# Moving residual products, norm statistics and maxima, and summing a bias on TensorE, in an 8-item transformer layer

**Trace summary.** One profiled execution on the slowest core, in us unless ns is written; L12 is line 12 of the kernel. 1 busy time (PEld: TensorE's weight loads), 2 busy tenths in 40 slices (PEclk: granted clock), 3 DMA queues, 4 the chain that ended last, 5 costly groups with the idle time before them and its releaser, 6 DMA issues.

```text
span 1308.4 us, 29771 instructions
## 1 busy us (share of the span) xinstructions
PE 1143.4 (87%) x11726; PEld 675.5 (52%) x11726; DVE 897.5 (69%) x2105; ACT 726.9 (56%) x1498; POOL 678.8 (52%) x856
## 2 busy tenths in 40 slices
PE   0535999899989999799998999899998999899887
PEld 0223436474546546384456646385365745375446
DVE  8663667686677766686576866687576866777455
ACT  1221776438563585538664485627764485636771
POOL 5411574518742476517744376616745287525951
PEclk9956999899999999999999999999999999999989
DMA  9495378134953369334893269333882349522010
GB/s 279 114 225 158 112 153 203 61 126 132 223 138 104 103 161 207 85 122 135 188 163 111 87 147 233 99 114 115 178 184 81 104 140 236 134 74 91 14 21 33
DMA packets 126217, 176.28 MB, mean 135 GB/s; under 512 B 11104, under 2 KB 95968, under 8 KB 122976
## 3 DMA queue, kind: packets, MB, share of 16 engines
q1 hardware_dynamic: 103168, 132.43, 35.2%
q0 software_dynamic: 22912, 41.95, 17.4%
HBM read 82.85 MB, written 85.07 MB: 128 GB/s over the span
## 4 chain that ended last, share of the span: by engine, by line
PE 58%; ACT 12%; POOL 10%; DVE 9%; issue 6%; DMA 3%; another core or an unknown queue 1%; SPq 0%; POOLq 0%; ACTq 0%; DVEq 0%
PE bank L1346 7%; PE bank L1143 6%; PE bank L1243 5%; PE bank L1144 5%; PE bank L1146 5%; PE bank L1437 4%; PE bank L1433 4%; PE bank L1434 4%; PE bank L1235 3%; ACT pool L1026 3%; DVE m_sb L748 3%; PE bank L1211 3%; ACT pool L974 2%; POOL pool L494 2%; PE bank L1175 2%
## 5 line engine op out<-in xcount | busy, mean ns | idle before, releaser
L1026 ACT ACTIVATE pool<-bank 128x512 f32<-128x512 f32 x512 | 280.5, 607 | 82.0 <-PE bank L1243 79.9
L748 DVE TENSOR_REDUCE m_sb<-bank 128x2 f32<-128x384 f32 x512 | 259.3, 550 | 82.0 <-PE bank L1251 57.8
L494 POOL TENSOR_SCALAR_AFFINE_SELECT pool<-pool 128x512 f32<-128x512 f32 x256 | 195.3, 764 | 111.9 <-ACT pool L1026 111.3
L433 POOL TENSOR_TENSOR rs<-ve,neghalf 128x1 f32<-128x1 f32 x64 | 36.7, 574 | 302.1 <-DVE ve L822 302.1
L1346 PE MATMUL bank<-pool,v_a 128*32 128x256 f32 (+2 forms) x2560 | 155.7, 335 | 11.5 <-POOL pool L499 8.7
L1235 PE MATMUL bank<-k_s,q_s 48*64 48x192 f16 x2048 | 95.1, 262 | 66.7 <-DVE m_sb L748 49.6
L1016 ACT ACTIVATE xn<-bank 128x256 f32<-128x256 f32 x120 | 46.0, 383 | 182.2 <-PE bank L1146 168.3
L1243 PE MATMUL bank<-q_s,k_s 128*128 128x256 f16 (+1 forms) x1024 | 139.8, 275 | 6.9 <-ACT pool L1026 3.8
L499 POOL TENSOR_SCALAR_AFFINE_SELECT pool<-pool 128x512 f32<-128x512 f32 x200 | 130.2, 651 | 0.0
L836 DVE TENSOR_TENSOR pool<-bank,pool 128x512 f16<-128x512 f32 x128 | 88.1, 688 | 61.3 <-ACT pool L1039 61.3
L1080 ACT ACTIVATE bank<-bank,c1c 128x512 f32<-128x512 f32 x128 | 84.8, 662 | 71.5 <-PE bank L1146 37.1
(11 more groups left out here) (174 smaller groups left out, 2445.1 us busy)
## 6 DMA issues: line engine op xcount, KB each, us to landing
pair_dram<-pool SPq DMA_DIRECT2D x96, 256.0 KB
xn<-xs_dram SPq DMA_DIRECT2D x40, 384.0 KB, 3.7
ys_dram<-xn SPq DMA_DIRECT2D x120, 128.0 KB, 1.8
q_s<-pair_dram SPq DMA_DIRECT2D x32, 384.0 KB
k_s<-pair_dram SPq DMA_DIRECT2D x32, 384.0 KB
x_sb<-in_L_attn_x SPq DMA_DIRECT2D x8, 1024.0 KB, 6.8
res_dram<-in_L_attn_x SPq DMA_DIRECT2D x8, 1024.0 KB, 7.5
res_dram<-xn POOLq DMA_DIRECT2D x8, 1024.0 KB, 8.2
```

The costliest lines, as they stand in the source:

```text
L494: nc.gpsimd.affine_select(out=p, in_=p, compare_op=ALU.is_ge, fill=0.0, base=0, pattern=[[0, 4], [1, 2 * W]], channel_multiplier=-1).then_ ...
L748: nc.vector.tensor_reduce(m_sb[:, 4 * g + par:4 * g + 4:2, t], max_bank(j, par)[:, 0:2 * WIN].rearrange("p (h c) -> p h c", h=2), AX.X, AL ...
L1026: nc.scalar.activation(prob[:, (k + 2) % 3, par::2, :], score_bank(k, par)[:, :].rearrange("p (h q) -> p h q", h=2), ACT.Exp, scale=EXP_SC ...
```

**Old kernel.**

| what | value |
|---|---|
| median of 3 runs | 1309.83 us (1305.75 to 1310.0) |
| profiled execution, its time / its span | 1310.15 us / 1308.4 us |
| mean granted TensorE clock | 0.967 |
| TensorE busy | 1143.4 us (87%) |
| VectorE busy | 897.5 us (69%) |
| ScalarE busy | 726.9 us (56%) |
| GpSimd busy | 678.8 us (52%) |
| chain that ended last, by engine | PE 58%, ACT 12%, POOL 10%, DVE 9%, issue 6%, DMA 3% |

**Computes.**

```python
xn = _layernorm(x, axis=-1)
x = x + attn_layer(xn) + ffn_layer(xn)

def attn_layer(x):                       # xn comes in
    a = sliding_window_attn(x, Wq, bq, Wk, bk, Wv, bv, Wo, bo)
    h = layer_norm(a + x, g1, b1)
    f = gelu(h @ W1 + c1) @ W2 + c2
    return layer_norm(f + h, g2, b2)

def ffn_layer(x):                        # xn comes in
    chosen = argmax(einsum('bsh,eh->bse', x, gate_w), axis=-1)
    expert_out = einsum('bsh,efh->bsef', x, expert_w)
    return x + einsum('bsef,bse->bsf', expert_out, one_hot(chosen))
```

**Change tried.**

- The normed rows have two buffers in turn (`xn2`). `xnbo`, its filling DMA and its adding DMA are gone. The bias `bo` is split into three float16 rows (`bo3`) and added by one more matmul ahead of each output product with Wo; VectorE adds the normed rows themselves.
- GpSimd does the eight products of the MLP residual before the scatters, and one of the eight sums behind each scatter.
- Statistics of the norm of item b+2 are closed at the end of item b's MLP part, and the eight normed tiles of item b+1 are written from step 1 of the attention part, not from step 5.
- In the MLP part, a score maximum stands ahead of the GELU remainder of the same unit, and the routing is two steps of one or two units later. `f_out` is cut into `f_centre` and `f_add`.
- SyncE loads the next input ahead of the sorted rows and not between the expert tiles. Transposes of the normed rows are spread over four steps, and the copy of the residual is at step 18.

```diff
-    XN_AT = 5
+    XN_AT = 1
-    RES_AT = XN_AT + T
+    RES_AT = 18
-        xnbo = sb("xnbo", [P, T, D], F32)
+        xn2 = [sb(f"xn{i}", [P, T, D], F32) for i in range(2)]
+        bo3 = sb("bo3", [P, D], F16)
+        rows16 = sb("rows16", [P, P], F16)
...
             def load_sorted(b, g):
                 if g == 0:
                     sp.wait_ge(scat.sem, scat.at(b, 16 * T))
-                    sp.wait_ge(xnbo_in.sem, xnbo_in.at(b, 16))
-                    sp.wait_ge(res_x.sem, res_x.at(b, 16))
+                    if b:
+                        sp.wait_ge(r1.sem, r1.at(b - 1, T))
...
             def sorted_tiles(b, x_next=True):
+                if x_next:
+                    load_x(b + 1)
                 load_sorted(b, 0)
                 load_sorted(b, 1)
                 for i in range(NT):
...
-                    if i == 2 and x_next:
-                        load_x(b + 1)
...
-            fill_bo(0)
             sorted_tiles(0)
...
-            def residual_mlp(b):
+            def products(b):
                 pool.wait_ge(nT_ps.sem, nT_ps.at(b, 4))
                 for t in range(T):
-                    nc.gpsimd.tensor_tensor(n1[:, t, :], n1[:, t, :], bc[:, 4, :], ALU.mult).then_inc(h_rdy.sem, 1)
+                    nc.gpsimd.tensor_tensor(n1[:, t, :], n1[:, t, :], bc[:, 2, :], ALU.mult).then_inc(h_rdy.sem, 1)
                 pool.wait_ge(h_rdy.sem, h_rdy.at(b, T))
-                for t in range(T):
-                    nc.gpsimd.tensor_tensor(n1[:, t, :], n1[:, t, :], bc[:, 5, :], ALU.add).then_inc(h_rdy.sem, 1)
-            def send(b):
+            def bias(b, t):
+                nc.gpsimd.tensor_tensor(n1[:, t, :], n1[:, t, :], bc[:, 3, :], ALU.add).then_inc(h_rdy.sem, 1)
+            def send(b, first=False):
                 for t in range(T):
                     ...
+                    if not first:
+                        bias(b - 1, t)
...
                 for hf in range(2):
                     rstd_half(b, hf)
+                products(b)
                 if not last:
-                    residual_attn(b + 1)
                     send(b + 1)
-                residual_mlp(b)
                 for t in range(T):
+                    if t == T - 1 and b < NB - 2:
+                        rstd(b + 2, 0, ve0, rs0)
                     rstd(b, 2, ve2, rs2, t)
...
             residual_b2(0)
-            residual_attn(0)
             pool.wait_ge(xs_fill.sem, 16)
-            send(0)
+            send(0, first=True)
             pool.wait_ge(prep.sem, N_PREP_D)
+            rstd(1, 0, ve0, rs0)
...
             def b_sum(b, t):
                 dve.wait_ge(wo_ps.sem, wo_ps.at(b, t + 1))
-                nc.vector.tensor_tensor(n1[:, t, :], OB[t % 2][:, 0:D], xnbo[:, t, :], ALU.add).then_inc(r1.sem, 1)
+                nc.vector.tensor_tensor(n1[:, t, :], OB[t % 2][:, 0:D], xn(b)[:, t, :], ALU.add).then_inc(r1.sem, 1)
...
                 for u in range(2 * FC):
+                    if u in W1_STEPS and not last:
+                        maxima(b + 1, 2 + W1_STEPS.index(u))
                     gelu_low(b, u)
...
-                    if u == 1 and not last:
+                    if u == 2 and not last:
                         routing_tiles(b + 1)
-                    if u in W1_STEPS and not last:
-                        maxima(b + 1, 2 + W1_STEPS.index(u))
-                    if u == 2 and not last:
                         routing_positions(b + 1)
-                    if u == 3 and not last:
+                    if u == 5 and not last:
                         routing_experts(b + 1)
...
+                    if t == T - 2 and b < NB - 2:
+                        c1_stage(b + 2)
                     if last or t < T - 1:
-                        f_out(b, t)
+                        f_centre(b, t)
+                        f_add(b, t)
+                    if t == T - 1 and b < NB - 2:
+                        xn_shift(b + 2)
...
+                        nc.tensor.matmul(OB[t % 2][:, 0:D], rows16[:, :], bo3[:, :], start=True, stop=False)
                         for c in range(DC):
-                            mm = nc.tensor.matmul(OB[t % 2][:, 0:D], aT[:, t % 2, c, :], wo[:, c, :], start=(c == 0), stop=(c == DC - 1))
+                            mm = nc.tensor.matmul(OB[t % 2][:, 0:D], aT[:, t % 2, c, :], wo[:, c, :], start=False, stop=(c == DC - 1))
```

More of the change, by code:

```diff
@@ L67, in build @@
     SHARED = range(18, 31, 2)
-    XN_AT = 5
+    XN_AT = 1
     XT_AT = 14
     QK_AT = 17
-    RES_AT = XN_AT + T
-    assert RES_AT < XT_AT and XT_AT + 2 < QK_AT
+    RES_AT = 18
+    assert XN_AT + T <= XT_AT and XT_AT + 3 <= QK_AT and XN_AT + T <= RES_AT
     WIN = 3 * W
@@ L125, in build @@
         c1c = sb("c1c", [P, FC], F32)
-        bc = sb("bc", [P, 6, D], F32)
+        bc = sb("bc", [P, 4, D], F32)
         iota8 = sb("iota8", [P, E], F32)
@@ L177, in build, with xn, xs, ys @@
         xs_h, xs_l = (pool2[:, (T + 2 + i) * D:(T + 3 + i) * D].bitcast(F16).rearrange("p (s c q) -> p s c q", s=2, c=DC) for i in range(2))
-        xs = xn[:, 0:2 * RUN, :]
-        ys = xn[:, 2 * RUN:T, :]
+        def xn(b):
+            return xn2[b % 2]
+        def xs(b):
+            return xn2[(b + 1) % 2][:, 0:2 * RUN, :]
+        def ys(b):
+            return xn2[(b + 1) % 2][:, 2 * RUN:T, :]
         bvb = g32[:, 0, 0:D].rearrange("p (c q) -> p c q", c=DC)
@@ L224, in build @@
         y_in = count("y_in", 16 * T)
-        res_cp, res_x, bo_in, xnbo_in = (count(n, 16) for n in ("res_cp", "res_x", "bo_in", "xnbo_in"))
+        res_cp, res_x = (count(n, 16) for n in ("res_cp", "res_x"))
         xs_fill = count("xs_fill", 0)
@@ L254, in build @@
         SVG = wcols(1024, DC * (D + E)).rearrange("p (c d) -> p c d", c=DC)
+        BO, BV = wcols(1024 + DC * (D + E), D), wcols(T * D + D, D)
         SW = pool0[:, :, :, :].rearrange("p a c t -> p (a c t)").bitcast(F32)
@@ L257, in build @@
         SW2 = SW[:, DC * F:DC * F + FC * D].rearrange("p (c d) -> p c d", c=FC)
-        SEX = [t[:, :, :].rearrange("p t d -> p (t d)").rearrange("p (e d) -> p e d", e=E) for t in (res_r, xnbo)]
+        SEX = [t[:, :, :].rearrange("p t d -> p (t d)").rearrange("p (e d) -> p e d", e=E) for t in (res_r, xn2[1])]
         @block.sync
@@ L270, in load_weights_a @@
                     (SVG[:, :, D:D + E], c_in(gateT)), (bqk[:, 0:2], bq_c), (bqk[:, 2:4], bk_c),
-                    (bc[:, 1], bv.partition_broadcast(P)), (bc[:, 3], b2.partition_broadcast(P)),
+                    (BV, bv.partition_broadcast(P)), (bc[:, 1], b2.partition_broadcast(P)),
                 ):
@@ L280, in load_weights_b @@
                     (cols[:, 0], g1_c), (cols[:, 1], b1_c), (c1c[:, :], c1_c),
-                    (bc[:, 0], bo.partition_broadcast(P)), (bc[:, 2], g2.partition_broadcast(P)),
-                    (bc[:, 4], g1_row.partition_broadcast(P)), (bc[:, 5], c2.partition_broadcast(P)),
+                    (BO, bo.partition_broadcast(P)), (bc[:, 0], g2.partition_broadcast(P)),
+                    (bc[:, 2], g1_row.partition_broadcast(P)), (bc[:, 3], c2.partition_broadcast(P)),
                     (rows, b1.partition_broadcast(P)),
@@ L322, in copy_x @@
                 sp.dma_start(res_dram[b], x_v[b]).then_inc(res_cp.sem, 16)
-            def fill_bo(b):
-                sp.dma_start(xnbo[:, :, :], bc[:, 0:1, :].broadcast_to([P, T, D])).then_inc(bo_in.sem, 16)
             def load_sorted(b, g):
@@ L329, in load_sorted @@
                     sp.wait_ge(scat.sem, scat.at(b, 16 * T))
-                    sp.wait_ge(xnbo_in.sem, xnbo_in.at(b, 16))
-                    sp.wait_ge(res_x.sem, res_x.at(b, 16))
+                    if b:
+                        sp.wait_ge(r1.sem, r1.at(b - 1, T))
                 if g >= 2:
                     sp.wait_ge(xs_ps.sem, xs_ps.at(b, RUN * (g - 1)))
-                sp.dma_start(xs[:, g % 2 * RUN:g % 2 * RUN + RUN, :],
+                sp.dma_start(xs(b)[:, g % 2 * RUN:g % 2 * RUN + RUN, :],
                              xs_dram[g * RUN * P:(g + 1) * RUN * P, :].rearrange("(t p) d -> p t d", p=P)).then_inc(xs_in[g % 2].sem, 16)
             def sorted_tiles(b, x_next=True):
+                if x_next:
+                    load_x(b + 1)
                 load_sorted(b, 0)
@@ L343, in sorted_tiles @@
                     sp.wait_ge(y_ev.sem, y_ev.at(b, i + 1))
-                    sp.dma_start(ys_dram[i * P:i * P + P, :], ys[:, i % 2, :]).then_inc(y_st[i % 2].sem, 16)
+                    sp.dma_start(ys_dram[i * P:i * P + P, :], ys(b)[:, i % 2, :]).then_inc(y_st[i % 2].sem, 16)
                     if i == 3:
@@ L454, in _ @@
             step(nc.gpsimd.memset(ones16[:, :], 1.0))
+            step(nc.gpsimd.memset(rows16[0:W, :], 2.0 / W))
+            step(nc.gpsimd.memset(rows16[W:P, :], 1.0 / W))
             for r in (3 * HD, W + 3 * HD):
@@ L504, in residual_xn @@
                 pool.wait_ge(xn_rdy.sem, xn_rdy.at(b, T))
```

(96 more changed lines are left out.)

3 lines of the change are left out of this document (removed).

**After the run.** The kernel now needs 2.0% more time.

The changed kernel took 1333.38 us (median of 9 runs, 1330.96 to 1340.12); the kernel before took 1309.91 us on the same chip (median of 10). The ratio is 1.0196, with a 95% interval of 1.0175 to 1.0218 (the two medians alone give 1.018): the change made the kernel slower, by 1.8 to 2.2%. The profiled executions have spans of 1333.4 and 1308.4 us, so the traces differ by 25.0 us.

A forecast was written before the change was run, and what follows sets the result against it. TensorE, busy 87% of the span, was taken to bound most of each turn. Net 2.7 us in seven turns, about 19 us, plus 5 before the first, took 1310 to 1286 us; it predicted 1287, range 1272 to 1305.

The forecast's parts named there:

- Maxima ahead of the GELU remainder: MLP part: TensorE's two waits for score maxima behind a GELU remainder, 1.06 and 1.23 us, nearly go; 2 us a turn.
- The statistics of the next norm off the chain: Head of attention part: GpSimd's 1.63 us power leaves the chain, normed tiles fill ScalarE's slack four steps sooner; 1.6 us a turn.
- The late scatter: Last scatter ends some 5 us later, sorted rows land just when TensorE wants them; may give back a microsecond a turn.
- its unlikely way to 1320 us: Late scatter makes TensorE wait some 3 us in seven turns, bias matmuls cost 7 us, idle time gained merely changes place.
- The bias matmul: Eight added products of 256 columns on TensorE, priced by a neighbour of eight in 0.87 us; 0.9 us a turn lost.
- Before the first turn: Scatter no longer waits for xnbo's filling, input loads no longer beside the expert results' 6.64 us store; 5 us for both.

**Why the prediction was wrong.**

The forecast was 1287 us, from 1272 to 1305, and a gain; the kernel took 1333.38 us, 2.0% longer. **The main cause is two new waits of TensorE in each of seven turns, with the granted clock at 0.50 to 0.61 in the 4 us behind 13 of the 14: one for the row maxima at step 8 of the attention part, held up because the last tile's adding was moved from step 1 to step 3, and one for the sorted rows of the experts, held up by GpSimd's sums between the scatters.** With that adding put back at step 1 alone the kernel took 1307.28 us (ratio 1.0001 to the kernel before, where the change has 1.0196); with the sums behind all scatters alone 1318.96 us (1.0093); with both 1290.81 us (0.9873). The steps of the ratio are: 0.9795 with the new order of the maxima alone in the kernel before, 0.0078 more with the rest of the change but without these two costs, and 0.0323 more with them, which makes 1.0196. In the bullets, "the turn read" is one turn, from 595 to 744 us in the kernel before and from 600 to 752 us in the changed one; the head of the attention part was read in the turn behind it.

- *Maxima ahead of the GELU remainder, worth 2 us a turn.* Right in kind, too small. With this part alone in the kernel before, it took 1280.47 us, 27 us less; a turn took 144.73 us and not 148.50, so 3.8 us less in each of seven. In the changed kernel the W1 stretch fell from 33.7 to 27.7 us. The forecast counted two waits of 1.06 and 1.23 us and left out the gap of 2.29 us marked "issue" in the same stretch and the clock of 0.50 behind it; neither is in the changed kernel's trace. That gap goes with the sums between the scatters and not with the new order: it ends at 689.79 us, when the maxima are done that VectorE starts at 688.71 us, after an idle stretch of 2.18 us that nothing in the trace releases. VectorE has such stretches in all kernels with the scatters in a row and in neither with sums between them.
- *The statistics of the next norm off the chain, worth 1.6 us a turn.* This term did not show. The power of 1.63 us did leave the chain, but the row maxima of the second head group were close behind: also with both costs undone, step 8 started 9.0 us after the first values, as in the kernel before (744.66 less 735.67, and 753.08 less 744.06), now behind a wait of 0.75 us for these maxima. So the shortened path ran into another that the forecast had not looked for. Moving the statistics alone was not tried.
- *The step that failed most: nothing was expected of cutting `f_out` in two and moving the adding to step 3.* In the kernel before, the last tile is centred and added in one go at step 1 of the next attention part; the change centres it at step 2 and adds it at step 3, lines that the diff leaves out. SyncE's list has the store of the finished item, which waits for that adding, ahead of the store of the row maxima. The adding ends 2.3 us later in the turn, and TensorE then waits at step 8, where it had not waited: 2.41 us behind the turn read, up to 4.04 in others, with the clock at 0.50 to 0.61 behind six of the seven waits. The forecast read the diff for work on VectorE and did not follow who waits for its semaphore `f2`. Put back at step 1, with centring and adding together, it gave 26 us.
- *The late scatter, "a microsecond a turn", which was left to the range.* The last scatter did end about 5 us later in the stretch, as forecast. TensorE, though, was ready 6.0 us sooner in the stretch, and not the 2 us counted, so that it waited 3.5 us a turn, and in the turn read 2.7 us more went to the low clock. The forecast had such a wait, of some 3 us, only as its unlikely way to 1320 us, with a chance of 0.08 for anything slower by over 0.5%, and no clock behind it. The net cost was smaller than these 6.2 us a turn, 1.0% of the time: with the scatters in a row VectorE halts for 2.3 us in most turns, and in the kernel with the sums behind the scatters TensorE's waits for the maxima are 20.4 us, where the changed kernel has 4.7.
- *The bias matmul, 0.9 us a turn lost.* It looks too high: the middle part grew by 0.45 us in the turn read, with the second DMA gone as well. It was not tried by itself.
- *Put at nothing: the transposes of the normed rows, spread over four steps.* TensorE waits for them 1.15 us in the turn read and 8.0 us in seven turns, where it did not wait before. What the spreading costs was not tried by itself.
- *Before the first turn, 5 us gained.* The first score products for the exponentials started at 133.44 us, and at 141.52 before; by the first gather of results 3.5 us of the 8.1 were left (192.04 and 195.54 us). Three of the kernels tried have the same program up to there as the changed one, and in their traces the first gather is at 193.53, 197.03 and 197.46 us. So whether anything was gained here stays open.

The balance in time: from the first gather to that of the last turn, the kernel before took 148.50 us a turn (1235.07 less 195.54, by seven) and the changed one 152.64, so in these two traces 28.9 us were lost in the turns and 3.5 gained ahead of them.

**What to carry to other kernels.**

When a step is moved later on one engine, follow its semaphore to every list that waits for it, DMA queues above all: what stands behind that wait in the same list moves too, though it needs nothing of it. When a stretch is shortened by several microseconds, look what it runs into: the slack of every transfer that was hidden behind it shrinks by as much. And look at the granted clock behind each wait of TensorE, as its length alone does not tell. In the changed kernel a wait of 3.48 us cost 2.7 us more; one of 2.41 us had the clock at 0.61 behind it, and one of 2.44 us had it at 1.00. With the last tile's adding put back at step 1, even a wait of 3.58 us, at 701.68 us, had 1.00 behind it.

**What the runs showed of the hardware.**

VectorE halts near the last of eight back-to-back scatters of GpSimd, with nothing in the trace that releases it. The view of VectorE's waits, for the kernel before and for the changed kernel with the sums behind the scatters (us in total, times, longest):

```profile
DVE m_sb L748 <- remote: 22.1, 10, 3.6
```

```profile
DVE m_sb L761 <- remote: 14.9, 7, 2.3
```

In the kernel before there is one such row of 2.18 to 3.62 us in each of the seven turns, and the maxima follow within 2.5 us of the start of the last scatter (688.71 us for a last scatter at 687.72 us). The two kernels with a sum of 0.73 us behind each scatter have no row of this kind on VectorE; all four with the scatters in a row have one in every turn. What the halt is was not tried by itself and stays open.

The store of 8 KB of row maxima takes longer to land behind a large store. In the changed kernel it took 4.28 us where SyncE issued it, at 756.17 us, 0.43 us after a store of 1 MB on the same queue. In the kernel before it took 4.2 us, at 745.51 us, right behind the same large store. With no large store just ahead of it, at 779.08 us of the changed kernel, it took 1.4 us. So the change did not make this transfer slower, it made it start later. The read back of `q_s`, which SyncE issues, took 1.78 and 1.89 us. The Trainium skill ("DMA: Bandwidth & Descriptors", Anatomy of one DMA — SWDGE (gpsimd) path) puts the fixed cost of a DMA that GpSimd issues near 2 us, most of it the receipt of the last write; the reads here are close to that, and the store alone is below it.
